# Four graph layers on one core: the order of TensorE's work in an attention slot, and the PSUM banks that go with it

### What is the reference?

```python
q, k, v = split_heads(x @ Wq), split_heads(x @ Wk), split_heads(x @ Wv)
sim = jnp.einsum('bhid,bhjd->bhij', q, k) * scale
sim = jnp.where(adjacency_mask[:, None, :, :], sim, neg)
attn = jax.nn.softmax(sim, axis=-1)
out = jnp.einsum('bhij,bhjd->bhid', attn, v)
out = out.transpose(0, 2, 1, 3).reshape(x.shape[0], x.shape[1], INNER)
return out @ Wo + bo
```

### What does the change do?

In a slot, the eight value products of head h-1 (two for each of four tiles) stand together behind the projections and chunks and ahead of the last two transposes; before, four stood behind the first two transposes and four at the slot's end. The transposes have two PSUM banks in place of three. The bank that this leaves, `rows_ps`, is the bank of the second row or output chunk ("x1"), which had borrowed the scores' fourth bank; only the very last one still does. The scores no longer wait for that chunk's reader.

```diff
--- before.py
+++ after.py
@@ -187,17 +187,20 @@
 
         return sum(c[0] != "y" for c in CHUNKS[:NUMBER[chunk] + 1])
 
-    KEY_BANK, VALUE_BANK, LAST_BANK = 4, 5, 6
-    MASKED_AT = {KEY_BANK: 1, VALUE_BANK: 2, LAST_BANK: 4}
-    RING, BANKS = 6, 3
+    KEY_BANK, VALUE_BANK = 4, 5
+    MASKED_AT = {KEY_BANK: 1, VALUE_BANK: 2}
+    OWN_BANK, TAIL_BANK = 2, 7
+    RING, BANKS = 6, 2
 
     def bank_of(chunk):
 
         n = NUMBER[chunk]
-        kind, _, part = chunk
+        kind, batch, part = chunk
         if n < len(BEFORE):
             return n % 4
-        return KEY_BANK if kind in "kq" else VALUE_BANK if kind == "v" or part == 0 else LAST_BANK
+        if kind == "y" and batch == ALL_BATCHES - 1 and part == 1:
+            return TAIL_BANK
+        return KEY_BANK if kind in "kq" else VALUE_BANK if kind == "v" or part == 0 else OWN_BANK
 
     def bank_before(chunk):
 
@@ -253,6 +256,7 @@
         oT = [sb(f"oT{i}", [P, OT_RING, ROWS], F32R) for i in (HI, LO)]
 
         pT_ps = psum("pT_ps", [P, BANKS, ROWS])
+        rows_ps = psum("rows_ps", [P, ROWS])
         scores_ps = psum("scores_ps", [P, 4, ROWS])
         oT_ps = psum("oT_ps", [P, ROWS])
 
@@ -303,7 +307,7 @@
     oT_lo = sem("oT_lo")
 
     def bank(chunk):
-        return (*(pT_ps[:, i] for i in range(BANKS)), oT_ps[:], scores_ps[:, 0], scores_ps[:, 2], scores_ps[:, 3])[bank_of(chunk)]
+        return (pT_ps[:, 0], pT_ps[:, 1], rows_ps[:], oT_ps[:], scores_ps[:, 0], scores_ps[:, 2], None, scores_ps[:, 3])[bank_of(chunk)]
 
     def tiles_of(j, group):
 
@@ -960,7 +964,7 @@
                     if first > 0:
 
                         pe.wait_ge(masked, first - 1 + m)
-                    for number in ((KEY_BANK,), (VALUE_BANK, LAST_BANK))[m]:
+                    for number in ((KEY_BANK,), (VALUE_BANK,))[m]:
                         read = max(read, bank_read(number, j - 1, group))
                     pe.wait_ge(front_read, read)
                     q = 2 * group + m
@@ -1022,17 +1026,15 @@
                     scores(j + 1, a)
                 transpose(h, 0)
                 transpose(h, 1)
-                times_values(h - 1, 0)
-                times_values(h - 1, 1)
                 chunk("k", 0)
                 chunk("q", 1)
                 chunk("v", 0)
                 chunk("x0", 1)
                 chunk("x1", 1)
+                for t in range(RT):
+                    times_values(h - 1, t)
                 transpose(h, 2)
                 transpose(h, 3)
-                times_values(h - 1, 2)
-                times_values(h - 1, 3)
 
             if begin is not None:
                 begin.finished(pe)
@@ -1052,6 +1054,7 @@
                 slot(h)
                 if h == HEADS_ALL and follow is not None:
                     pe.wait_ge(pT_lo, RT * HEADS_ALL)
+                    pe.wait_ge(front_read, NUMBER["y", ALL_BATCHES - 1, 0])
                     pe.wait_ge(masked, 2 * RT * PAIRS_ALL)
                     follow.pe(pe)
```

### What does the profiler show before the change?

How to read it: one execution, slowest core, us unless ns; L and a number is a source line. 1 busy time by engine, 2 the same in 40 slices (tenths; PEclk the granted TensorE clock), 3 DMA queues, 4 the chain that set the end, 5 groups by cost and what they waited for, 6 DMA issues and landing times.

```text
span 3686.4 us, 62199 instructions
## 1 busy us (share of the span) xinstructions
PE 3597.9 (98%) x21300; PEld 2972.5 (81%) x21300; DVE 2655.5 (72%) x6298; ACT 2539.4 (69%) x5277; POOL 2241.1 (61%) x2312
## 2 busy tenths in 40 slices
PE   7999999999999999999999999999999998999998
PEld 6888888888888888887888888888888886788887
DVE  7888888888888888866555555555555554888886
ACT  6888989888889888864444444444444443888887
POOL 7777788778778787733333433334334333877874
PEclk9999999999999999999999999999999998999999
DMA  2112110010000100111000000000000001111111
GB/s 67 58 57 64 65 55 22 27 35 27 28 28 27 35 25 23 38 64 39 28 21 21 21 21 21 21 21 21 21 20 21 21 12 53 44 55 47 61 55 35
DMA packets 144175, 131.43 MB, mean 36 GB/s; under 512 B 6416, under 2 KB 142736, under 8 KB 143888
## 3 DMA queue, kind: packets, MB, share of 16 engines
q1 hardware_dynamic: 143888, 127.56, 10.8%
HBM read 93.99 MB, written 33.55 MB: 35 GB/s over the span
## 4 chain that ended last, share of the span: by engine, by line
PE 78%; ACT 10%; DVE 9%; issue 2%; POOL 1%; DMA 0%; POOLq 0%; DVEq 0%; ACTq 0%
PE L_front_ps L1708 13%; PE L_hp_ps L1779 9%; PE L_scores_ps L1708 9%; PE L_oT_ps L1008 9%; PE L_pT_ps L991 9%; PE L_scores_ps L971 7%; PE L_scores_ps L908 6%; ACT L_probs L670 6%; PE L_scores_ps L937 5%; PE L_ha_ps L1795 5%; PE L_scores_ps L921 4%; ACT L_pT L685 3%; DVE L_pT L809 2%; DVE L_probs L787 1%; DVE L_stats L405 1%
## 5 line engine op out<-in xcount | busy, mean ns | idle before, releaser
L566 POOL TENSOR_SCALAR L_probs<-L_probs,L_row_recip 128x512 f32<-128x512 f32 x1024 | 700.1, 700 | 271.0 <-DVE L_row_recip L796 266.7
L1473 POOL TENSOR_TENSOR L_a<-L_a_full,L_a 128x512 fp32r<-128x512 f32 x256 | 338.6, 1323 | 800.4 <-ACT L_a_full L1523 800.3
L670 ACT ACTIVATE L_probs<-L_probs,L_row_shift 128x512 f32<-128x512 f32 x1024 | 736.7, 720 | 111.8 <-DVE L_row_shift L787 108.9
L809 DVE TENSOR_TENSOR L_pT<-L_pT_ps,L_pT 128x512 fp32r<-128x512 f32 x1024 | 678.4, 683 | 66.2 <-ACT L_pT L685 55.3
L685 ACT ACTIVATE L_pT<-L_pT_ps 128x512 fp32r<-128x512 f32 x1024 | 582.2, 599 | 131.9 <-PE L_pT_ps L991 125.8
L787 DVE CUSTOM_DVE_ANT_0 L_probs<-L_scores_ps,L_mask 128x512 f32<-128x512 f32 x1024 | 651.0, 685 | 22.4 <-PE L_scores_ps L971 22.4
L1521 ACT ACTIVATE L_a<-L_a_full 128x512 fp32r<-128x512 f32 x256 | 161.9, 632 | 689.3 <-DVE L_a_full L1653 689.1
L1008 PE MATMUL L_oT_ps<-L_pT,L_v_sb 128*128 128x512 f32 x2048 | 602.9, 416 | 5.0 <-ACT L_oT_part L655 5.0
L991 PE MATMUL L_pT_ps<-ident,L_probs 128*128 128x128 f32 x4096 | 546.8, 276 | 9.0 <-POOL L_probs L566 6.9
L991 PEld LDWEIGHTS L_pT_ps<-ident,L_probs 128*128 128x128 f32 x4096 | 452.5, 141 | 107.7 <-issue 72.4
L971 PE MATMUL L_scores_ps<-L_kT,L_qT 64*128 64x512 f32 x3072 | 430.0, 409 | 9.7 <-DVE L_normed_x L755 5.8
(11 more groups left out here) (150 smaller groups left out, 5986.4 us busy)
## 6 DMA issues: line engine op xcount, KB each, us to landing
L_x_sb<-x SPq DMA_DIRECT2D x64, 512.0 KB, 4.0
res<-x SPq DMA_DIRECT2D x64, 512.0 KB, 3.8
x<-res SPq DMA_DIRECT2D x48, 512.0 KB, 3.5
L_adj_sb<-adj SPq DMA_DIRECT2D x48, 256.0 KB, 2.9
out<-res SPq DMA_DIRECT2D x16, 512.0 KB, 3.9
L_adj_sb<-adj_t SPq DMA_DIRECT2D x16, 256.0 KB, 4.2
L_first_stage<-L_qkv SPq DMA_DIRECT2D x2, 768.0 KB, 7.1
L_later_stage<-L_qkv SPq DMA_DIRECT2D x8, 192.0 KB, 2.5
```

The source lines that it names most:

```text
L566: nc.gpsimd.tensor_scalar(part, part, row_recip[:, h % 4, q:q + 1], 1.0, ALU.mult, ALU.mult,).then_inc(probs_ready, 1)
L670: nc.scalar.activation(part, part, ACT.Exp, bias=row_shift[:, h % 4, q:q + 1], scale=-1.0, accum_out=row_sum[:, h % 4, q:q + 1],).then_inc ...
L809: nc.vector.tensor_tensor(pT[LO][:, i % RING], pT_ps[:, i % BANKS], exact(pT[HI][:, i % RING]), ALU.subtract).then_inc(pT_lo, 1)
L1473: nc.gpsimd.tensor_tensor(a_sb[LO][:, t], a_full[:, t], exact(a_sb[HI][:, t]), ALU.subtract).then_inc(tanh_lo, 1)
```

### What were the times without the change?

| | |
|---|---|
| median of three runs | 3693.05 us (3692.92 to 3693.05) |
| the profiled execution | 3688.29 us, span 3686.4 us, granted clock 0.994 |
| TensorE matmul busy | 3597.9 us, 98% |
| TensorE weight load busy | 2972.5 us, 81% (overlaps the matmuls) |
| VectorE busy | 2655.5 us, 72% |
| ScalarE busy | 2539.4 us, 69% |
| GpSimd busy | 2241.1 us, 61% |
| 800 to 1600 us, in layer 1: TensorE, VectorE, ScalarE, GpSimd | 795.55, 667.30, 700.73, 604.58 us of 800 |

### Faster or slower?

New time over old: 1.0104, so slower.

The changed kernel takes 3730.61 us (median of four runs, 3730.47 to 3732.27) against 3693.05 us: the ratio is 1.0104 with a 95% interval of 1.0091 to 1.0116. It is slower by 37.6 us.

A forecast was written before the change was run, and what follows sets the result against it. TensorE, 98% busy, would now wait on a ScalarE-VectorE loop: 3.55 + 1.90 = 5.45 us per slot against 5.31, 0.14 more. Over 256 heads that is 36 us, taken as 32: 3725 us, range 3655 to 3775.

The forecast's parts named there:

- The direction and the sum: Whole kernel: slower, 3725 us, 32 us more; chances 0.60 slower, 0.28 faster, 0.12 within 0.2%.
- loop through ScalarE and VectorE: From last transposes through copies, remainders and first mask to the next projection: 3.55 us, formerly covered by four value products.
- A wait in every slot: At each slot's next projection: TensorE arrives after 3.29 us, the loop needs 3.55; 0.14 us more per slot, 256 heads.
- The saving of TensorE: Eight value products in a row: 1.9 us instead of 2.02, so TensorE alone needs 0.12 us less per slot.
- Two banks of transposes: At the next slot's transposes: with two banks they also wait for remainders, ready only about then; no separate size given.
- The chunk's own bank: Output chunk in its own bank: removes a wait that hardly shows; no size given.

### Why was the prediction right in its sum, and where it was wrong inside?

The main cause of the measured outcome, 37.6 us more, is the place of the last four value products. With all eight of them ahead of the last transposes TensorE has 3.40 us of work between the last transposes of a slot and the next slot's first projection, where it had 5.35 us. In that stretch ScalarE copies two tiles, VectorE subtracts them and masks the next scores, and the projection may not start before that mask, because it writes the bank that the mask reads. With the last four products alone put back behind the last transposes, everything else as changed, the kernel took 3687.87 us, while the kernel before took 3692.34 us on the same chip. With the new order alone and the old banks it took 3733.68 us, with the new banks alone and the old order 3690.23 us, where the kernel before took 3691.54 us. So the order makes the loss and the banks don't.

Slots come in pairs: an even one with the projections k and v, and an odd one with q and then a row chunk, an output chunk, or nothing more (a plain slot). The loss differs by kind.

- **The direction and the sum.** The prediction said that a loop through ScalarE and VectorE, which the four products had covered, would come to the surface: 3725 us, 32 us more. Measured were 3730.61 us. That such a loop sets the pace was right; that the sum came so close is partly luck, since a small loss put on every slot happened to add up to a larger one on some.
- **A wait in every slot.** The prediction put the loop at 3.55 us from the last transposes to the projection, against 3.29 us of TensorE work, and so 0.14 us more in each of 256 slots. That step failed. Where the two engines are prompt, the mask is done 3.15 us after the transposes begin, TensorE arrives after 3.40 us and nothing waits: 45 even slots behind output chunks rose by 1.3 us in all. The loss lies in the slots in and behind those odd slots that have row chunks or nothing, where the two engines lag and the mask ends 3.8 to 3.9 us after the transposes begin. 81 even slots behind them lost 24.8 us, and these odd slots themselves 12.2 us. The prediction took its loop from a single slot in which ScalarE began 0.69 us after the transposes. In the same trace of the kernel before, ScalarE began on average 0.63 us after the last transposes of slots with output chunks, but 1.46 us after those of plain slots and 1.73 us after those of slots with row chunks.
- **Who lags.** A plain slot of layer 1 is 6.73 us of TensorE work, but VectorE, with the row statistics, needs 7.50 us from first mask to first mask, in the old order as in the new. With shorter statistics this round fell to 6.97 us, the slots behind plain ones fell back to the level of before, and the kernel came to 3716.40 us. Behind slots with row chunks ScalarE is late. With a shorter copy of q on ScalarE those slots fell by 15.9 us in all and the kernel came to 3715.95 us, and the slots behind plain ones did not move. The same shorter copy brought the old order 8.0 us, since there too the scores of layers 0 and 1 wait for row chunks that pass through ScalarE. So about half of that gain is not shown to come from the lost room. In layer 3 it does: such slots fell by 5.0 us in the new order and by 0.5 us in the old.
- **The saving of TensorE.** The prediction took 0.12 us off each slot, because eight products in a row would take 1.9 us instead of 2.02. They took 1.88 us, but the neighbours gave it back: transposes ahead of scores take 0.96 us instead of 0.79 ahead of products, and a projection behind transposes takes 1.48 us instead of 1.38. An even slot without waits is 8.19 us long where it was 8.18. Only slots with output chunks got shorter, by 5.1 us in all.
- **Two banks of transposes.** The prediction had the next transposes wait for remainders, and the trace shows that: 13.6 us in 34 waits. But with three banks and the new order the projection's weights waited in the transposes' place, and in layer 1 even slots behind plain ones were 8.49 us long with either number. A wait that a trace names need not be the one whose removal helps.
- **The chunk's own bank.** The prediction said that it removes a wait that hardly shows. With the new banks alone and the old order the slots behind row chunks fell by 5.0 us in all, plain slots rose by 2.6 us, and the time stayed.

The Trainium skill, Perfetto Trace Analysis, section "Optimization Strategy", advises to look for the instruction that releases the idle engine, and to make that dependence start sooner or end faster. The runs agree: two pieces of work shortened on engines that are 68% and 71% busy over the span gave 14.7 and 14.2 us, though not all of either has to do with the new order.

### What carries over to other kernels?

Where engines work in program order through a ring of buffers, look at how much work the bounding engine has between handing a tile over and needing the answer back: that is the room by which the others may lag, and it should cover their slowest slots, not their mean and not the one slot that was looked at. In this kernel four independent matmuls right behind the hand-over gave this room at no cost; moving them ahead of it added no work to any engine and cost 37.6 us. Before adding a buffer, ask whether the next instruction would not wait for the same engine anyway.

### What did the runs show of the hardware that was not expected?

A group's cost depends on its neighbour. Eight transposes took 0.79 to 0.85 us from start to start ahead of value products and 0.96 us ahead of the scores, whose matmuls use 64 rows. A projection of six matmuls took 1.38 us behind value products and 1.48 us behind transposes. The four value products took 1.11 us ahead of the scores, 1.01 us ahead of a projection and, behind a projection with only the last four products put back, 0.94 us ahead of transposes. So regrouping moved such tenths about, and the sum of a slot without waits stayed within 0.02 us.
